# A gated sum on GpSimd, its half in the weights, and the gate's bias as a two-row product on TensorE

## The diff under test

The bias is no longer added by VectorE: a product of two rows of ones with two rows that hold the high and low part of the bias adds it in PSUM, after the six products of `gate_x`. ScalarE's tanh reads PSUM. The projection weights of the context are halved in the setup, so that the gated sum becomes a plain addition, which GpSimd does, ahead of `expand_self` in its list. The bias is loaded as one row in place of a broadcast to 128 rows; its low part goes to the second row by a DMA.

```diff
@@ sync, setup
+            sp.dma_start(bias_raw, a["b_gate"].unsqueeze(0)).then_inc(s_vec, 16)
-            for dst, name in ((bgate_bc, "b_gate"), (normw_bc, "norm_w"), (wpost_bc, "ln_post_attn_w")):
+            for dst, name in ((normw_bc, "norm_w"), (wpost_bc, "ln_post_attn_w")):
...
+            sp.wait_ge(bias_split, 3)
+            sp.dma_start(bias2[1:2, :].bitcast(F32), bias_lo.bitcast(F32)).then_inc(s_l0, 16)
             sp.dma_start(token_i[:, :], a["token_ids"]).then_inc(s_cw, 16)
@@ gpsimd
+            def fuse(j, p):
+
+                pool.wait_ge(gmc_done, j + 1)
+                after(pool, x1_done, j)
+                after(pool, ss0_done, j)
+                gp.tensor_tensor(fused[:, :], gmc[:, :], xin[p][:, :], ALU.add).then_inc(fused_done, 1)
...
                 do(rotate2, 1)
                 do(rstd_h1, 2)
+                do(fuse, 0)
                 do(expand_self, 1)
@@ scalar
-            sc.activation(gw_hi[:, 0:D], wmT, ACT.Copy)
+            sc.activation(gw_hi[:, 0:D], wmT, ACT.Copy, scale=0.5)
...
             act.wait_ge(s_vec, 80)
+            sc.activation(bias2[0:1, :], bias_raw, ACT.Copy).then_inc(bias_split, 1)
+            sc.activation(ones2[:, :], nhalf[0:2, :].to_broadcast([2, P]), ACT.Copy, scale=-2.0).then_inc(bias_split, 1)
...
             def tanh(j, p):
-                act.wait_ge(zb_done, j + 1)
-                sc.activation(th[:, :], zb[:, :], ACT.Tanh, scale=0.5).then_inc(th_done, 1)
+                act.wait_ge(mz_ready, j + 1)
+                sc.activation(th[:, :], B[2][:, D:2 * D], ACT.Tanh, scale=0.5).then_inc(th_done, 1)
@@ vector
-            ve.tensor_tensor(gw_lo[:, 0:D], wmT, gw_hi[:, 0:D].bitcast(F32), ALU.subtract)
+            ve.scalar_tensor_tensor(gw_lo[:, 0:D], wmT, 0.5, gw_hi[:, 0:D].bitcast(F32), ALU.mult, ALU.subtract)
...
             dve.wait_ge(s_vec, 80)
+            dve.wait_ge(bias_split, 1)
+            ve.tensor_tensor(bias_lo, bias_raw, bias2[0:1, :].bitcast(F32), ALU.subtract).then_inc(bias_split, 1)
...
-            def add_bias(j, p):
-                dve.wait_ge(mz_ready, j + 1)
-                ve.tensor_tensor(zb[:, :], B[2][:, D:2 * D], bgate_bc[:, :], ALU.add).then_inc(zb_done, 1)
-
             def gate_context(j, p):
 
                 dve.wait_ge(th_done, j + 1)
+                after(dve, fused_done, j)
                 ve.scalar_tensor_tensor(gmc[:, :], th[:, :], 1.0, B[2][:, 0:D], ALU.add, ALU.mult).then_inc(gmc_done, 1)
-
-            def fuse(j, p):
-                dve.wait_ge(gmc_done, j + 1)
-                ve.scalar_tensor_tensor(fused[:, :], gmc[:, :], 0.5, xin[p][:, :], ALU.mult, ALU.add).then_inc(fused_done, 1)
...
                 do(split_qkv(1), 0)
-                do(add_bias, 0)
                 do(gate_context, 0)
-                do(fuse, 0)
                 do(shift_cross(0), 2)
@@ tensor, gate_x
                 split3(B[2][:, D:2 * D], xhi, xlo, wg1_hi, wg1_lo, D, KT, lambda k: slice(k * D, (k + 1) * D),
-                       lambda: pe.wait_ge(xlo_done, j + 1))
+                       lambda: pe.wait_ge(xlo_done, j + 1), end=False)
+                if once(j):
+                    pe.wait_ge(s_l0, 48)
+                    pe.wait_ge(bias_split, 3)
+                te.matmul(B[2][:, D:2 * D], ones2[:, :], bias2[:, :], start=False, stop=False, skip_group_check=True)
```

More of the change, by code:

```diff
@@ L83, in build @@
         before = cst[:, CONST["before"]]
-        bgate_bc = sb("bgate_bc", D)
+        bias2, ones2 = sb("bias2", D, F32R, 2), sb("ones2", P, F32R, 2)
         normw_bc = sb("normw_bc", D)
@@ L115, in build @@
         achi, aclo = sb("achi", P, F32R), sb("aclo", P, F32R)
-        zb, th, gmc, fused = sb("zb", D), sb("th", D), sb("gmc", D), sb("fused", D)
+        th, gmc, fused = sb("th", D), sb("gmc", D), sb("fused", D)
         junk, junk2 = sb("junk", D), sb("junk2", D)
@@ L140, in build @@
         h1 = two(sb, "h1", D)
+        bias_raw, bias_lo = junk2[0:1, :], x1hi[0:1, :]
         ss2, v2 = sb("ss2", 1), sb("v2", 1)
@@ L191, in build @@
         s_hi = sem("hi_split")
+        bias_split = sem("bias_split")
         s_pe_set = sem("setup_product")
@@ L196, in build @@
         (xW_ready, xW_copied, s0_ready, nmax0_done, p0_done, rs0_done, p0n_done,
-         p0T_ready, p0T_copied, acT_ready, achi_done, aclo_done, mz_ready, zb_done, th_done,
+         p0T_ready, p0T_copied, acT_ready, achi_done, aclo_done, mz_ready, th_done,
          gmc_done, fused_done, ss0_done, v0_done, rstd0_done, x1_done, ss1_done, v1_done, rstd1_done,
@@ L202, in build @@
              "rs0_done", "p0n_done", "p0T_ready", "p0T_copied", "acT_ready", "achi_done", "aclo_done", "mz_ready",
-             "zb_done", "th_done", "gmc_done", "fused_done", "ss0_done", "v0_done",
+             "th_done", "gmc_done", "fused_done", "ss0_done", "v0_done",
              "rstd0_done", "x1_done", "ss1_done", "v1_done", "rstd1_done", "x1T_ready", "x1hi_done",
@@ L1068, in _, with split3 @@
             pe.wait_ge(s_init, 28)
-            def split3(dst, xhi, xlo, whi, wlo, width, k_tiles, col, wait_low):
+            def split3(dst, xhi, xlo, whi, wlo, width, k_tiles, col, wait_low, end=True):
                 n, total = 0, 3 * k_tiles
@@ L1077, in split3 @@
                         for w in ws:
-                            last = te.matmul(dst, xs[:, k * P:(k + 1) * P], w[:, col(k)], start=n == 0, stop=n == total - 1, skip_group_check=True)
+                            last = te.matmul(dst, xs[:, k * P:(k + 1) * P], w[:, col(k)], start=n == 0, stop=end and n == total - 1, skip_group_check=True)
                             n += 1
```

## The program it belongs to

```python
memory_proj = einsum('bme,de->bmd', memory, W_mem)
scores = einsum('bnd,bmd->bnm', hidden_states, memory_proj) / sqrt(256)
memory_context = einsum('bnm,bmd->bnd', softmax(scores), memory_proj)
gate_input = concatenate([hidden_states, memory_context], axis=-1)
gate = sigmoid(einsum('bnf,df->bnd', gate_input, W_gate) + b_gate)
fused = hidden_states + gate * memory_context
x = rmsnorm(fused) * norm_w
# then: rmsnorm, qkv of one of two experts per token, rotary, causal attention,
# dense, cross-attention, and a gated MLP of one of two experts per token
```

## Baseline

| | us |
|---|---|
| time, median of 3 runs | 957.61 (957.14 to 960.48) |
| span of the profiled execution | 956.2 |

### Profiler output for the unedited kernel

The page is one execution under the profiler, slowest core; times in us unless marked ns, Lnnn a source line. Parts: engine busy times, 40 slices in busy tenths (PEclk is TensorE's granted clock), DMA queues, the critical chain, the costliest instruction groups (busy, mean ns, idle before and its releaser), DMA issues.

```text
span 956.2 us, 22703 instructions
## 1 busy us (share of the span) xinstructions
PE 860.9 (90%) x7103; PEld 691.0 (72%) x7104; DVE 695.9 (73%) x1490; ACT 558.1 (58%) x1586; POOL 479.3 (50%) x1009
## 2 busy tenths in 40 slices
PE   3599999899999899999999999999849999999994
PEld 3466776667776667777667777666629999999994
DVE  5588888888888888888888888888524454545452
ACT  3466667776666777666777666777523343434341
POOL 3244555444554444554544555544524666666662
PEclk9799999999999999999999999999959999999998
DMA  6000101000001100001100001100000011111110
GB/s 210 24 23 28 30 28 55 28 28 28 28 28 52 31 28 28 28 28 46 37 28 28 28 28 42 41 28 6 7 23 28 30 44 37 40 37 40 38 39 17
DMA packets 29607, 33.98 MB, mean 36 GB/s; under 512 B 5423, under 2 KB 26992, under 8 KB 29584
## 3 DMA queue, kind: packets, MB, share of 16 engines
q1 hardware_dynamic: 25360, 25.14, 8.7%
q0 software_dynamic: 4224, 8.56, 2.9%
HBM read 25.27 MB, written 8.55 MB: 35 GB/s over the span
## 4 chain that ended last, share of the span: by engine, by line
PE 74%; ACT 17%; DVE 3%; issue 3%; DMA 1%; POOL 0%; ACTq 0%; SPq 0%; POOLq 0%; DVEq 0%
PE bank L1078 39%; PE bank L1085 15%; PE bank L1215 7%; ACT kself L596 5%; PE bank L1062 4%; PE bank L1199 4%; ACT qself L604 2%; ACT vbd L618 2%; PE bank L1141 2%; ACT probs L651 2%; ACT junk L547 1%; PE bank L1123 1%; ACT cqT L542 1%; ACT th L566 1%; PE bank L1183 1%
## 5 line engine op out<-in xcount | busy, mean ns | idle before, releaser
L385 POOL TENSOR_TENSOR v<-ss,eps 128x1 f32<-128x1 f32 x129 | 24.2, 187 | 301.9 <-ACT junk L547 295.6
L1199 PE MATMUL bank<-kself,qself 128*64 128x256 f32 x512 | 70.4, 396 | 34.5 <-ACT qself L604 34.5
L1085 PE MATMUL bank<-cst,probs 128*128 128x128 f32 x512 | 83.9, 287 | 11.2 <-ACT probs L651 11.0
L839 DVE TENSOR_TENSOR bank<-bank,mx 128x512 f32<-128x512 f32 x128 | 89.5, 700 | 4.4
L837 DVE TENSOR_REDUCE mx<-bank 128x8 f32<-128x512 f32 x128 | 87.3, 682 | 7.3 <-PE bank L1263 5.1
L1078 PE MATMUL bank<-mlp_hi,dense_hi 128*128 x264 | 87.5, 335 | 1.5 <-DVE dense_lo L1022 1.1
L1078 PE MATMUL bank<-qkv_hi,x1hi 128*128 128x512 f32 x192 | 86.2, 449 | 0.0
L1085 PEld LDWEIGHTS bank<-cst,probs 128*128 128x128 f32 x512 | 56.5, 143 | 40.3 <-ACT probs L651 26.8
L1078 PE MATMUL bank<-mlp_lo,dense_hi 128*128 x264 | 84.2, 321 | 0.0
L379 POOL TENSOR_TENSOR tick<-nhalf 1x1 f32<-1x1 f32 x261 | 48.0, 184 | 64.4 <-DVE probs L1028 42.1
L582 ACT ACTIVATE l_part<-bank,scal 128x256 f32<-128x256 f32 x96 | 45.7, 476 | 54.3 <-PE bank L1078 54.3
(11 more groups left out here) (214 smaller groups left out, 2569.7 us busy)
## 6 DMA issues: line engine op xcount, KB each, us to landing
xcT<-in_xcT SPq DMA_DIRECT2D x32, 192.0 KB, 2.4
mlp_raw<-in_mlp_w SPq DMA_DIRECT2D x32, 134.0 KB, 2.2
xin<-in_x SPq DMA_DIRECT2D x32, 128.0 KB, 2.1
h_rows<-h SPq DMA_DIRECT2D x32, 128.0 KB, 2.0
cin<-in_ctx SPq DMA_DIRECT2D x32, 64.0 KB, 2.4
mlp_lo<-in_qkv_w SPq DMA_DIRECT2D x2, 768.0 KB, 8.7
mlp_lo<-in_l_w SPq DMA_DIRECT2D x1, 640.0 KB, 5.4
kself<-h_rows,gi POOLq DMA_INDIRECT x33, 2.9
```

Of the source, the lines that this page charges most:

```text
L839: ve.tensor_tensor(s3, s3, ms.unsqueeze(2).to_broadcast([P, HH, SEQ]), ALU.subtract).then_inc(done[h], 1)
L1085: last = te.transpose(dst[:, t * P:(t + 1) * P], src[:, t * P:(t + 1) * P], ident)
L1199: last = te.matmul(B[3 + h][64 * b:64 * b + 64, c * QUART:(c + 1) * QUART], qself[h][:, c * P + 64 * b:c * P + 64 * b + 64], kself[h][:, ( ...
```

## A guess before measuring

First-phase turns of 20.6 us were taken as paced by ScalarE for about 5 us, then TensorE, never VectorE. The product's +3.8 us, setup about even, less 0.6 us for VectorE's waits, gave 960.8 us, between 955.5 and 966.0.

## Timing with the edit

Change in run time: +1.2%.

| | before | after |
|---|---|---|
| time, median | 957.54 us (4 runs) | 969.66 us (968.22 to 970.04, 4 runs) |
| span of the profiled execution | 956.2 us | 968.2 us |
| VectorE busy | 695.9 us | 625.5 us |
| GpSimd busy | 479.3 us | 501.3 us |
| TensorE matmul busy | 860.9 us | 876.7 us |

The ratio is 1.0116, 95% interval 1.0096 to 1.0135: the kernel is slower by 12 us, while VectorE has 70 us less to do.

What follows compares the result with a forecast made beforehand.

Steps and rivals of the forecast that it cites:

- the price of the product: First phase, TensorE's stretch without waits: one added 256-column product per turn at 0.12 us, 32 turns, 3.8 us.
- GpSimd's part: First phase: GpSimd's sum ahead of the expansion ends at 333.75, before TensorE's scores at 334.08; 0.3 us of slack hides it.
- The way to a slower end: GpSimd's sum and expansion take over 3.2 us, putting kself on the chain each turn: 13 us more, 971 us.
- VectorE's freed time: First phase: VectorE gets about 2.5 us back per turn, but ScalarE, in order and busy, starts no sooner; no gain.
- The setup and the first turns: Before the first turn: small added operations cost about 0.5 us; the first tanh, not awaiting the addition, returns about as much.
- unseen waits of VectorE: Waits of VectorE that shrink unseen, for which 0.6 us was taken off the sum.

## Looking back

### Why the prediction was wrong

The forecast was 960.8 us, no change by the bound of 0.5%, in a range that ended at 966.0. The kernel took 969.66 us, and the time before 957.54.

**The cause.** The bias is now added by a TensorE product of two rows that stands between products of 128 rows, in the stretch of the turn where TensorE sets the pace. From the third gate product to the first context product it is 1.07 us with it and 0.61 us without it, so it takes 0.46 us, and each turn of the pipeline grew by 0.41 us, from 20.56 to 20.97 us. Over the 29 full turns that hold the product this is 11.9 us. With that product alone changed and the sum left on VectorE, the kernel took 970.2 us: the whole loss. With the same product over 128 rows, 126 of them zeros, and all the rest of the change kept, it took 958.4 us. So the loss is not the extra product but its row count.

**The step that failed: the price of the product.** The prediction priced it by its neighbours, products of 128 rows and 256 columns that start 0.12 us apart, which gave 32 x 0.12 = 3.8 us. For a product of 128 rows that price was right: it took 0.12 us. With two rows it took 0.46 us. Products of 128 rows hide their weight load under the product ahead of them. The two-row product's weights load only as it starts, about 0.2 us after the last product ahead, and the weights of the transposes behind it load only as they start. So the overlap is lost twice. A second two-row product right behind the first added only 0.12 us, so what costs is the passage from 128 rows to two and back. A product of 64 rows costs as one of two does (the turn grows by 0.40 us), one of 96 rows as one of 128 (0.07 us). The Trainium skill, TensorEngine Tiling (Array Packing), section Key Properties, says "Changing tiling mode (not just tile) drains the TensorE", and its Available Configurations list tiles of 128, 64 and 32 rows. No row here names a mode. The runs agree with that rule if products of up to 64 rows count as another mode than those of 96 and 128: the weights of the two-row product load at 353.12, the start of the product itself, where those of its neighbours load about 0.1 us ahead, and the cost begins between 96 and 64 rows.

**The row that would have told it.** The kernel before has such a passage in each turn: the scores of the cross-attention have 64 rows, and products of 128 rows follow. Its timeline there:

```profile
331.35 0.19 PEld L1078 LDWEIGHTS bank<-qkv_hi,x1hi 128*128 128x128 f32 x1 [0.81 <-issue]
331.35 0.50 PE L1078 MATMUL bank<-qkv_hi,x1hi 128*128 128x512 f32 x1
331.46 0.19 PEld L1078 LDWEIGHTS bank<-qkv_lo,x1hi 128*128 128x128 f32 x1
331.69 0.39 PE L1078 MATMUL bank<-qkv_lo,x1hi 128*128 128x512 f32 x1
```

The first product's weights load at its own start, 331.35, after 0.81 us without a load that are put down to no one ("issue"), and the second product comes 0.34 us after the first; the later ones are 0.23 us apart. So the row shows that the overlap is lost at such a passage; how much two passages cost in the dense stretch it doesn't show. A product is priced from the neighbour of its own row count.

**GpSimd's part stayed hidden, as predicted, with its size off.** The prediction had the sum and the expansion of kself end on GpSimd 0.3 us before TensorE needs kself, hidden behind ScalarE's copy of qself. The sum took 0.72 us, not the 0.98 us of GpSimd's other operations of 128x256, and the slack was 0.53 us. That 0.98 is a mean over operations of 0.73 to 1.22 us, as their row by tile shows (ns min/median/max):

```profile
L424 POOL TENSOR_TENSOR rot<-qk,trig x50: 730/980/1222, 100.1 to 594.7; 128x256 f32<-128x256 f32 x50
```

With the sum alone moved the kernel took 955.95 us, ratio 0.9987 (0.9971 to 1.0003). The way to a slower end that the prediction named, kself on the chain, is not what happened, though its 971 us lie close to the time measured. The match is an accident of numbers.

**VectorE's freed time bought nothing that can be told from the spread, as predicted.** Its busy time fell by 70 us, and its operation on the sum, 2.09 us beside GpSimd's expansion, is gone; in the first turn, where GpSimd was idle, that operation took 0.42 us:

```profile
22.72 0.42 DVE L888 SCALAR_TENSOR_TENSOR fused<-gmc,xin 128x256 f32<-128x256 f32 x1
```

The Trainium skill, SBUF — State Buffer, section "Who interferes with whom", says that a VectorE instruction with two SBUF inputs contends with a GpSimd instruction that reads SBUF; those two durations agree with it. Yet the exponentials stayed behind ScalarE's own order: from ScalarE's copy of cqT, from which the turns are counted, to the exponentials it is 4.91 us before and 4.87 us after, and that 0.04 us is tanh's, not VectorE's.

**The smaller terms.** The prediction gave nothing for tanh reading PSUM instead of SBUF. It brought 0.04 us a turn, as the copy behind tanh (kT) comes 0.44 us after the one ahead of it (cqT) and not 0.48; it does so too with the sum left on VectorE. The setup and the first turns were taken as even and came out ahead: the first copy of cqT comes at 60.2 us instead of 61.2, and at 60.2 too with only the bias product changed. Ahead of the second tanh ScalarE waited 3.31 us for VectorE's addition before, and 2.08 us for TensorE after. The 0.6 us taken off for unseen waits of VectorE has nothing that settles it: with the sum alone moved, 31 turns took 0.7 us less, which lies within the spread of the times, and beside the two-row product the same move shortened a turn by only 0.01 us. The last turn of the profiled execution, in which the granted clock fell from 1.00 to 0.50, the level of 1.2 GHz, for about 3 us, adds 1.27 us (17.50 to 18.77 us). The kernel with the product over 128 rows has the same slow turn (18.77 us), and took 958.4 us.

What stays open: whether the same two-row product beside the 64-row scores, where the passage is paid anyway, would cost less, and why the clock fell in the last turn. No run here tests either.

### What to carry to other kernels

Adding a bias by a product of one or two rows is not free where TensorE sets the pace: between products of 128 rows it took 0.46 us a turn here, and 0.12 us when the same two rows were padded with zeros to 96 or 128. Before pricing an added product by its neighbours, see in the timeline whether its row count is theirs; a weight load that starts together with its own product, in a stretch where the others load ahead, is the sign of a passage here. A mean over a group can mix two durations, as the 0.98 us did; look at the least and the greatest. And relief of an engine that is not on the chain of the turn (70 us of VectorE here) is worth what the chain says: here nothing that could be told from the spread.

### What the runs showed of the hardware

- A TensorE product of 2 or 64 rows between products of 128 rows takes about 0.34 us more than one of 96 or 128 rows with the same 256 columns (1.07 against 0.73 us over the same stretch), at a granted clock of 1.00.
- The extra is paid once for a run of such products: the second cost 0.12 us.
- ScalarE's tanh of 128x256 float32 took 0.38 us from PSUM and 0.41 us from SBUF.
- GpSimd adds two 128x256 float32 tiles in 0.72 us and multiplies as many elements, in halves of heads, in 0.73 to 1.22 us; VectorE took 0.42 us for such a sum when GpSimd was idle and 2.09 us beside an expansion on GpSimd of 1.89 us.
